# Cross-attention of a second layer, taken by pairs of key tiles on one core

## The diff under test

The 13 key tiles become seven groups: six pairs and one single tile. For each group TensorE issues the scores of the next pair, then three maxima products (two in the last group), the values of the pair, the turns of that group, and then two more maxima products (none in the last group). Before, each key tile had its turns, two or three maxima products, the scores of the tile after next, and its values. The order of the ring, of ScalarE and of VectorE follow, ScalarE now copies a turn in the group in which it was made, and the buffer of probabilities has four places instead of three. The ring keeps its three banks. The deviations of the layer norms are taken as the exponential of minus half a logarithm, with one step of Newton's on VectorE behind them, and one table set is loaded once at the start of the layer in place of the loads around each deviation.

```diff
@@ -776,11 +776,12 @@
-    KEYS_AT = {3: 0, 5: 1, 7: 2, 9: 3}
-    VALUES_KT, SHIFTED_KT, ATTENTION_KT, PROJECT_KT, QUERY_KT = 1, 2, 4, 6, 10
-    NORMED_KT, PRODUCT_KT = 8, 11
-    SINGLE_AT = {kt: 2 * KT + i for i, kt in enumerate((0, 4, 6, 8, 11, 12))}
-    COPY_LATER = 1
+    PAIRS = [(kt, kt + 1) for kt in range(0, KT - 1, 2)] + [(KT - 1,)]
+    LAST_PAIR = len(PAIRS) - 1
+    KEYS_AT = {2: 0, 3: 1, 4: 2, 5: 3}
+    VALUES_AT, SHIFTED_AT, ATTENTION_AT, PROJECT_AT, NORMED_AT, PRODUCT_AT, QUERY_AT = 0, 1, 1, 3, 4, 6, 6
@@ -794,6 +795,12 @@
         n = RUN_M.get((s, place))
         return [] if n is None else [(n // 32, n % 32)]
+    def first_products(g):
+        return [4 * g, 4 * g + 1] + ([2 * KT + g] if g < LAST_PAIR else [])
+    def second_products(g):
+        return [4 * g + 2, 4 * g + 3] if g < LAST_PAIR else []
     def ends_batch(T):
         return T >= 0 and T % G1 == G1 - 1
...
@@ -896,7 +903,7 @@
         KX = sb("KX", [P, G1, KT * P], F32R)
         QM = sb("QM", [P, 2, 2, LQ], F32R)
         QS = sb("QS", [P, 2, 2, LQ], F32R)
-        pT = sb("pT", [P, 3, 1024])
+        pT = sb("pT", [P, 4, 1024])
         mxc = sb("mxc", [P, 2, QT, HG, NCH])
         OT = sb("OT", [P, LQ])
         rden = sb("rden", [P, 2, QT, HG])
...
@@ -1203,7 +1211,7 @@
             def maxima_products(c, ms):
                 for m in ms:
                     qt, k, j = product(m)
-                    if m == 0 or m == SINGLE_AT[0]:
+                    if m == 0:
                         pe.wait_ge(r_act, ACT_DONE["Q", c])
                     to = take(("M", c, m))
                     nc.tensor.matmul(to[:, 0:CH], QM[half_rows(j // 2), c % 2, j % 2, qt * P:(qt + 1) * P],
...
@@ -1346,41 +1354,51 @@
             for c in range(SA):
                 T = SA + c
-                for kt in range(KT):
-                    if kt == VALUES_KT:
+                for g, pair in enumerate(PAIRS):
+                    if g < LAST_PAIR:
+                        for kt in PAIRS[g + 1]:
+                            cross_scores(T, kt)
+                    elif T + 1 < TASKS:
+                        for kt in PAIRS[0]:
+                            cross_scores(T + 1, kt)
+                    if c + 2 < SA:
+                        maxima_products(c + 2, first_products(g))
+                    for kt in pair:
+                        cross_values(T, kt)
+                    if g == VALUES_AT:
                         turn_values(T - 1)
-                    if kt == SHIFTED_KT and T + 1 < TASKS:
+                    if g == SHIFTED_AT and T + 1 < TASKS:
                         turn_shifted(T + 1)
-                    if kt in KEYS_AT and c + 3 < SA:
-                        turn_keys(c + 3, KEYS_AT[kt])
-                    if kt == QUERY_KT and c + 3 < SA:
+                    if g in KEYS_AT and c + 3 < SA:
+                        turn_keys(c + 3, KEYS_AT[g])
+                    if g == QUERY_AT and c + 3 < SA:
                         turn_queries(c + 3)
-                    if kt == ATTENTION_KT and ends_batch(T - 1):
+                    if g == ATTENTION_AT and ends_batch(T - 1):
                         turn_attention(T - 1)
-                    if kt == PROJECT_KT and ends_batch(T - 1):
+                    if g == PROJECT_AT and ends_batch(T - 1):
                         project(T - 1)
-                    if kt == NORMED_KT and normed_at(c) is not None:
+                    if g == NORMED_AT and normed_at(c) is not None:
                         turn_normed("x", xhc, xn2, normed_at(c))
-                    if kt == PRODUCT_KT and normed_at(c) is not None:
+                    if g == PRODUCT_AT and normed_at(c) is not None:
                         cross_products(normed_at(c))
                     if c + 2 < SA:
-                        if kt in SINGLE_AT:
-                            maxima_products(c + 2, [SINGLE_AT[kt]])
-                        maxima_products(c + 2, [2 * kt, 2 * kt + 1])
-                    if kt + 2 < KT:
-                        cross_scores(T, kt + 2)
-                    elif T + 1 < TASKS:
-                        cross_scores(T + 1, kt + 2 - KT)
-                    cross_values(T, kt)
+                        maxima_products(c + 2, second_products(g))
             turn_values(TASKS - 1)
             turn_attention(TASKS - 1)
             project(TASKS - 1)
         @block.scalar
         def _(act):
+            logs = [0]
             def deviation(layer, lo, hi, ag, count, sd):
                 act.wait_ge(ag, count)
-                nc.scalar.activation(std[:, layer, QT * lo:QT * hi], mv[:, layer, QT * lo:QT * hi, 1], ACT.Sqrt, bias=eps_c[:]).then_inc(sd, 1)
+                i = logs[0] = logs[0] + 1
+                to = std[:, layer, QT * lo:QT * hi]
+                nc.scalar.activation(to, mv[:, layer, QT * lo:QT * hi, 1], ACT.Ln, bias=eps_c[:]).then_inc(log, 1)
+                act.wait_ge(log, i)
+                nc.scalar.activation(to, to, ACT.Exp, scale=-0.5).then_inc(sd, 1)
             def normed_copy(use, to, layer, b):
                 act.wait_ge(r_mm, filled((use, b)))
...
@@ -1464,32 +1482,33 @@
                         queries_copy(*RUN_TURN[s][1:])
                 if s == 6:
                     deviation(1, 0, 1, ag2, 1, sd2)
-                    act.preload_act_table(ACT.Exp)
+            values_copy(SA - 1)
+            probabilities(SA, 1)
             for c in range(SA):
                 T = SA + c
-                for kt in range(KT):
-                    if not (c == 0 and kt == 0):
-                        probabilities(T, kt)
-                    if kt == 0:
-                        values_copy(T - 1)
-                    turned = kt - COPY_LATER
-                    if turned == SHIFTED_KT and T + 1 < TASKS:
+                for g in range(len(PAIRS)):
+                    if g < LAST_PAIR:
+                        for kt in PAIRS[g + 1]:
+                            probabilities(T, kt)
+                    elif T + 1 < TASKS:
+                        probabilities(T + 1, 0)
+                        values_copy(T)
+                        probabilities(T + 1, 1)
+                    if g == SHIFTED_AT and T + 1 < TASKS:
                         shifted_copy(T + 1)
-                    if turned in KEYS_AT and c + 3 < SA:
-                        keys_copy(c + 3, KEYS_AT[turned])
-                    if turned == QUERY_KT and c + 3 < SA:
+                    if g in KEYS_AT and c + 3 < SA:
+                        keys_copy(c + 3, KEYS_AT[g])
+                    if g == QUERY_AT and c + 3 < SA:
                         queries_copy(c + 3)
-                    if turned == ATTENTION_KT and ends_batch(T - 1):
+                    if g == ATTENTION_AT and ends_batch(T - 1):
                         attention_copy(T - 1)
-                    if turned == NORMED_KT and normed_at(c) is not None:
+                    if g == NORMED_AT and normed_at(c) is not None:
                         normed_copy("x", hTc[:], 1, normed_at(c))
-                    if c == 0 and kt == 3:
+                    if c == 0 and g == 1:
                         deviation(1, 1, B - 1, ag2, B - 1, sd2)
-                        act.preload_act_table(ACT.Exp)
-                    if c == 2 and kt == 1:
+                    if c == 2 and g == 1:
                         deviation(1, B - 1, B, ag2, B, sd2)
-                        act.preload_act_table(ACT.Exp)
             values_copy(TASKS - 1)
             attention_copy(TASKS - 1)
...
@@ -1508,9 +1527,22 @@
                         last = nc.vector.bn_aggr(mv[:, layer, t, :], stats[:, t, :])
                 last.then_inc(ag_done, 1)
+            newton = [0]
             def inverse(layer, lo, hi, sd, count, rs):
                 dve.wait_ge(sd, count)
-                nc.vector.reciprocal(rstd[:, layer, QT * lo:QT * hi], std[:, layer, QT * lo:QT * hi]).then_inc(rs, 1)
+                k, cols = newton[0], slice(QT * lo, QT * hi)
+                newton[0] += 4
+                y, r, v = std[:, layer, cols], rstd[:, layer, cols], mv[:, layer, cols, 1]
+                nc.vector.tensor_tensor(r, y, y, ALU.mult).then_inc(root, 1)
+                nc.vector.tensor_scalar(v, v, eps, 1.0, ALU.add, ALU.mult).then_inc(root, 1)
+                dve.wait_ge(root, k + 2)
+                nc.vector.tensor_tensor(r, r, v, ALU.mult).then_inc(root, 1)
+                dve.wait_ge(root, k + 3)
+                nc.vector.tensor_scalar(r, r, -0.5, 1.5, ALU.mult, ALU.add).then_inc(root, 1)
+                dve.wait_ge(root, k + 4)
+                nc.vector.tensor_tensor(r, r, y, ALU.mult).then_inc(rs, 1)
             def normed(layer, b, to, use, rs, count, xn):
                 dve.wait_ge(rs, count)
...
@@ -1631,26 +1663,26 @@
             for c in range(SA):
                 T = SA + c
-                for kt in range(KT):
-                    if kt == VALUES_KT:
+                for g in range(len(PAIRS)):
+                    if c + 2 < SA:
```

(53 more changed lines are left out.)

## What the kernel has to compute

```python
B, LX, E, H = 8, 256, 128, 16        # head width HD = 8, context of 1601 keys
def _ln(x, g, b):
    m = jnp.mean(x, axis=-1, keepdims=True)
    v = jnp.var(x, axis=-1, keepdims=True)
    return (x - m) / jnp.sqrt(v + EPS) * g + b
...
h = _ln(x, ln1_g, ln1_b)             # self-attention, causal
...
h = _ln(x, ln2_g, ln2_b)
q = (h @ ca_wq + ca_bq).reshape(Bx, Lx, H, HD) * scale
k = (y @ ca_wk + ca_bk).reshape(Bx, Ly, H, HD)
v = (y @ ca_wv + ca_bv).reshape(Bx, Ly, H, HD)
q, k = _apply_rope(q, ...), _apply_rope(k, ...)
s = jnp.einsum('blhd,bmhd->bhlm', q, k)
a = jnp.einsum('bhlm,bmhd->blhd', jax.nn.softmax(s, axis=-1), v)
x = x + (a @ ca_wo + ca_bo)
```

## The kernel as it stood

| What | Before |
|---|---|
| median of three runs | 2483.93 us |
| profiled execution | 2484.68 us, span 2482.8 us |
| TensorE / VectorE / ScalarE busy over the span | 95% / 78% / 71% |
| TensorE / VectorE / ScalarE busy from 2000 to 2050 us | 49.91 / 39.65 / 37.52 us of 50 |
| granted clock of TensorE from 1850 to 2400 us | 1.00 |
| copy of turned queries on ScalarE (two parts) | 0.84 us |
| table load of ScalarE, one on each side of a deviation | 1.28 us each |

### One profiled run, no edit

The page is one execution under the profiler, slowest core; times in us unless marked ns, Lnnn a source line. Parts: engine busy times, 40 slices in busy tenths (PEclk is TensorE's granted clock), DMA queues, the critical chain, the costliest instruction groups (busy, mean ns, idle before and its releaser), DMA issues. The chain is left out here.

```text
span 2482.8 us, 41923 instructions
## 1 busy us (share of the span) xinstructions
PE 2360.6 (95%) x15776; PEld 1448.1 (58%) x15776; DVE 1938.1 (78%) x3175; ACT 1756.4 (71%) x2680; POOL 1221.1 (49%) x602
## 2 busy tenths in 40 slices
PE   5999999999999999999999967899999999999997
PEld 4666766766666666767667633555444444444444
DVE  4888888888888889888888864566778778877862
ACT  3777777777777777777777734655777777777775
POOL 0568678688587686696696783521210211112000
PEclk9999999999999999999999986999999999999999
DMA  3000000000000000000000001000100000000001
GB/s 88 14 1 29 14 1 29 15 1 28 14 1 29 14 29 1 14 29 1 1 29 1 1 28 49 1 1 1 56 29 1 29 29 25 6 29 1 1 1 27
DMA packets 25366, 43.24 MB, mean 17 GB/s; under 512 B 3016, under 2 KB 21968, under 8 KB 23120
## 3 DMA queue, kind: packets, MB, share of 16 engines
q1 hardware_dynamic: 25168, 40.56, 4.8%
HBM read 25.87 MB, written 14.68 MB: 16 GB/s over the span
## 5 line engine op out<-in xcount | busy, mean ns | idle before, releaser
L1557 DVE TENSOR_REDUCE la_mxc<-la_ring 128x1 f32<-128x402 f32 x1024 | 536.4, 570 | 145.8 <-PE la_ring L1209 133.5
L577 ACT ACTIVATE SP<-SP 128x1024 f32<-128x1024 f32 (+1 forms) x448 | 440.5, 1004 | 231.3 <-DVE SP L688 230.6
L1398 ACT ACTIVATE la_pT<-la_st 128x1024 f32<-128x1024 f32 (+1 forms) x448 | 453.8, 1025 | 147.6 <-PE la_st L1239 111.9
L570 ACT COPY SP<-S 128x512 f32<-128x512 f32 (+1 forms) x832 | 467.0, 592 | 97.9 <-PE S L378 59.4
L676 DVE TENSOR_TENSOR mxk<-S,mxk 128x512 f32<-128x512 f32 (+1 forms) x704 | 484.9, 689 | 59.7 <-ACT SP L570 13.2
L688 DVE TENSOR_TENSOR SP<-SP,pM 128x1024 f32<-128x1024 f32 (+1 forms) x448 | 499.9, 1135 | 0.7 <-PE pM L440 0.7
L314 POOL TENSOR_TENSOR acc<-SP 128x2048 f32<-128x2048 f32 x64 | 294.4, 4599 | 335.0 <-ACT SP L577 334.3
L423 PE MATMUL pO<-SP,V 128*64 128x256 f32 (+1 forms) x3328 | 417.2, 388 | 8.3 <-DVE OA L696 8.3
L376 PE MATMUL S<-qh,cTh 128*128 128x512 f32 (+1 forms) x832 | 346.1, 416 | 2.3 <-DVE ql L662 1.4
L318 POOL TENSOR_TENSOR acc<-SP,acc 128x2048 f32<-128x2048 f32 x64 | 292.9, 4576 | 83.0 <-ACT SP L577 81.7
L378 PE MATMUL S<-qh,cTl 128*128 128x512 f32 (+1 forms) x832 | 327.7, 394 | 0.0
(11 more groups left out here) (207 smaller groups left out, 3191.1 us busy)
## 6 DMA issues: line engine op xcount, KB each, us to landing
kv_scratch<-kv SPq DMA_DIRECT2D x8, 1664.0 KB, 5.4
la_kvb<-kv_scratch SPq DMA_DIRECT2D x8, 1664.0 KB, 7.0
ctx_tok<-in_ctx SPq DMA_DIRECT2D x8, 768.0 KB
out<-xs SPq DMA_DIRECT2D x4, 256.0 KB, 2.3
SP<-in_L_xattn_wq SPq DMA_DIRECT2D x1, 512.0 KB, 3.7
SP<-in_L_xattn_wk SPq DMA_DIRECT2D x1, 512.0 KB, 4.6
V<-in_L_xattn_wv SPq DMA_DIRECT2D x1, 512.0 KB, 5.2
wo_sb<-in_L_xattn_wo SPq DMA_DIRECT2D x1, 512.0 KB, 5.4
```

What stands on the lines that cost most here:

```text
L570: nc.scalar.copy(SP[0:w, n % NB, tile_slot(t), :], ring[(KT * n + t) % RING][0:w, :]).then_inc(s_ev, 1)
L577: nc.scalar.activation(tiles, tiles, ACT.Exp).then_inc(ex, 1)
L1398: nc.scalar.activation(pT[0:w, i % 3, :], st[i % 2][0:w, :], ACT.Exp).then_inc(ex, 1)
L1557: nc.vector.reduce_max(mxc[:, c % 2, qt, j, k:k + 1], bank(("M", c, m))[:, 0:CH], AX.X).then_inc(r_dve, 1)
```

## Timing with the edit

Run time went up by 2.5%.

| | Before | After |
|---|---|---|
| median | 2483.7 us (four runs) | 2545.23 us (2537.36 to 2549.61, four runs) |
| profiled execution / span | 2484.68 / 2482.8 us | 2543.97 / 2542.2 us |
| four tasks, granted clock 1.00 | 88.17 us | 95.14 us |
| rest of the cross-attention behind its first task | 665.18 us | 729.84 us |

The kernel is slower: the ratio after to before is 1.0248, with a 95% interval of [1.0228, 1.0267]. A task is measured here from one copy of its finished values (operation COPY into `la_OT`) to the next.

A forecast was written before the change was run, and what follows sets the result against it. TensorE was taken to bound the cross-attention before. Thirty tasks at 0.5 to 1.3 us more add 15 to 39 us, less some 4 us for table loads, to the 2483.7 us before: 2508 us, range 2465 to 2540.

The forecast's parts named there:

- What the change was worth to TensorE: Each cross-attention pair loses two switches between matmul kinds: an estimated 0.1 us for scores, up to 0.15 us for values.
- The wait in the pairs: In cross-attention pairs, the next group's third product waits for a bank until 1.6 us; a pair takes 3.5 us, not 3.37.
- The term that was mis-sized: A cross-attention task takes 0.5 to 1.3 us more, 30 tasks 15 to 39 us more.
- shorter turns give some back: In cross-attention groups with shorter turns, some of the pairs' added time is given back; no size stated.
- an estimated 1 us at the head: At a task's end the third product also waits for the queries' copy, 0.84 us behind an exponential: about 1 us more.
- The table loads: Table loads that go save some 4 us of the kernel.
- The other side: Early reductions keep the ring from holding TensorE: pair about 2.9 us, task near 19, kernel about 2410; chance of faster 0.18.

## Afterwards

### Why the direction was right and the size was wrong

**The main cause.** The forecast was 2508 us, slower than before; the kernel took 2545.23 us. A task below is one thirty-second of the cross-attention (four heads of one batch entry), and a plain task is one with no work for a batch besides, at a granted clock of 1.00. Drawn together in pairs, TensorE's work no longer fitted the ring of three banks, nor the new order of ScalarE. Two waits came of it: one in every pair, for VectorE to free a bank, and one at the head of every task (where one task ends and the next begins), for ScalarE. The granted clock was lower behind some of the second. With the turns (transposes of keys, queries and values) moved behind the last two maxima products and the finished values copied behind both exponentials, pairs kept, the kernel took 2486.32 us in place of 2545.23 us, level with before within 0.34%. That is the number that shows it. It isn't all: with only the new deviations the kernel before took 2473.66 us, so pairs in the mended order still cost about 13 us. A plain task is 0.29 us longer (21.68 against 21.39), some 8 us over 28 tasks, and one wait of 0.48 us for the copy of the queries is left in it; the other 5 us no run parts.

**What the change was worth to TensorE was read rightly.** The prediction granted pairs up to 0.25 us less of switching between kinds of matmul. With the reductions halved, so that the ring doesn't hold TensorE, a pair with a turn of keys takes 3.15 us in place of 3.37; a part of that 0.22 us can be the short wait for the ring that the pairs of before had too. The Trainium skill, in TensorEngine Tiling (Array Packing), section Key Properties, says that changing the tiling mode drains TensorE. The traces agree with it: sixteen value matmuls in a row take 1.00 us, two sets of eight 1.14 us.

**The wait in the pairs was right.** The prediction said that the third product would wait 1.6 us from the start of the two before it, for VectorE's reductions, with only the scores to fill that time, and that a pair would take 3.5 us. The trace shows 1.59 us and 3.55 to 3.57. Against 3.37 before that is 0.19 us more, where the prediction had 0.13. Halving the reductions alone brought the pair to 3.15 us, and so did moving the turns alone.

**The term that was mis-sized is the task.** Over 30 tasks the prediction put 15 to 39 us, a whole task at 0.5 to 1.3 us more. It measured 2.08 us more in a plain task (21.39 to 23.47) and 1.74 us on the mean of four (88.17 to 95.14 us). The three pairs with a full turn of keys make 3 x 0.19 = 0.6 us of the 2.08. The rest of the task grew by 1.5 us, from about 11.3 to 12.8.

For that rest the prediction had two steps. One was that shorter turns give some back. That step failed: the group with the small last turn of keys takes 3.18 us, and 2.76 with the reductions halved, and the group behind the head 3.41 and 2.99, so the ring holds TensorE by 0.42 us there just as in the full pairs. With the reductions halved a plain task takes 21.16 us, 2.31 less. The other step was an estimated 1 us at the head, for the copy of the queries. The size was near, and by luck in part: TensorE stands 0.84 us there, but 0.62 of it is for the second exponential of the next task and only 0.22 for the queries. The prediction missed that ScalarE's new order puts the copy of the finished values, which waits for a task's last values, between the two first exponentials of the next task. Putting that copy behind both exponentials and the queries one group earlier cut the head from 6.20 to 5.02 us and a plain task by 0.97 us. Moving that copy alone, with the turns already moved, cut a plain task from 22.34 to 21.68 us.

**The term that was missing is the clock.** The prediction left it at its level of before. In the kernel after the granted clock falls to 0.50 (1.2 GHz) behind the head of some tasks, which cost 12.6 us over 24 tasks. Together, 28 tasks at 1.74 us and those 12.6 us make 61 us of the 64.7 us that the profiled run is longer behind the first task of the cross-attention.

**The table loads were right in kind.** The prediction gave 4 us of gain for loads that go. With the deviations alone changed, the kernel of before took 2473.66 us in place of 2480.65, 7.0 us less. The Trainium skill, in ScalarE: Activation LUTs, section Table sets: the hidden batching unit, says that logarithm and exponential share one set, while exponential and square root don't. The traces agree, with four pairs of loads of 1.28 us around the square roots before, and a single load, at the layer's start, after.

**The other side.** The prediction's way to a faster kernel, about 2410 us, asked for a ring that doesn't hold TensorE. The ring held it in every pair of a plain task. With the reductions halved, which takes that wait away, the kernel still took 2468.13 us, with the waits at the head left in.

### What to carry to other kernels

When matmuls of one kind are drawn together, look at what used to lie between a buffer's producer and its next use: with three banks and reductions of 0.5 us, two products need 1.6 us of other work before three more can follow, and the grouping had left 0.5 us. Move the work that needs no bank soon (here the turns) into that gap before judging the grouping. And walk the order of each helper engine at the seam between two tasks: a copy that waits for the last result must not stand ahead of what the next task needs first.

### What was not expected of the hardware

In the traces the granted clock fell behind waits of well under a microsecond each. In the table, turns moved is the kernel after with the turns behind the last two maxima products of a group; reductions halved has each maximum taken over half the columns; head mended has the finished values copied behind both exponentials and the queries turned one group earlier; the first form of both has these two together, and the second form leaves the queries where they were. The waits are those at the head of a task; the clock is that of 1850 to 2350 us:

| Kernel | TensorE's waits at the head, us | Granted clock | Plain task, us | Kernel, us |
|---|---|---|---|---|
| before | none | 1.00 | 21.39 | 2483.7 |
| after | 0.62 + 0.22 | 0.98 | 23.47 | 2545.23 |
| turns moved | 0.62 + 0.24 | 0.92 | 22.34 | 2538.23 |
| reductions halved | 0.62 + 0.23 | 0.99 | 21.16 | 2468.13 |
| head mended | 0.30 | 1.00 | 22.50 | 2505.26 |
| both, first form | 0.55 + 0.43 + 0.41 | 0.96 | 22.18 | 2523.26 |
| both, second form | 0.48 | 1.00 | 21.68 | 2486.32 |

With the head mended the clock stayed at 1.00 in every task, though the ring's waits in the pairs were still there; with both treated in the second form one task of those 500 us had 0.93 and the others 1.00. In the other four changed kernels it fell behind some heads and not others. A kernel made faster in its pairs could so be hardly faster in the end: the moved turns saved 1.13 us in a plain task and at most 7 us in the kernel. The Trainium skill, in TensorE: Matmul & The Clock Gate, section What's actually happening, says that "the default state is throttled, and activity releases the throttle". The traces agree in kind: the level falls from 2.4 to 1.2 GHz behind the stretch in which TensorE stands, as in the 4 us with 3.16 us of matmuls. Why the moved turns had 0.92 and the kernel after 0.98, with the same waits at the head, no run here settles. Nearest to a trial of the cause come the turns moved and the second form of both, which differ only in the place of one copy on ScalarE: with the waits of 0.62 + 0.24 us the clock over the whole of each run was 0.958 to 0.964, and with the one of 0.48 us 0.977 to 0.983. A wait put in by itself wasn't tried, so that the waits at the head are what lowers the clock is likely and not shown.

The clock also came back sooner at the layer's start in the profiled run of the kernel after (0.86 from 1520 to 1530 us, where before had 0.50), and its cross-attention was 7.7 us ahead at the end of its first task. That lead isn't the change's. Up to the cross-attention the kernel with the head mended has the same code, and its clock there was 0.50, and 0.56 in the 10 us that follow; its copy of the self-attention's last values began at 1743.34 us, where the kernel after had 1735.61 and the kernel before 1742.62. With only the deviations changed it was 1742.13 us. So the start of the layer differs by up to 8 us between single profiles of the same code, and what a stage costs is better read from its own start than from the kernel's.
